# Feature products in groups of four over seven banks, and a few more unread products around a layer boundary

## The chip, the cores and the metric

The kernel runs as one program on all 8 cores of one Trainium2 chip, each core on its own batch element. A time is the device time of the slowest core in microseconds (us). TensorE (PE in the profile) does the matrix products, VectorE (DVE) and ScalarE (ACT) the elementwise work, GpSimd (POOL) some of it, SyncE (SP) issues transfers.
## The reference

Four graph layers are applied in turn to x (8 batch elements, 1024 nodes, 64 features) with one 1024x1024 adjacency matrix. Each is `x = x + layer(relu(layernorm(x)))`. What matters here:

```
# first layer: hypergraph attention, ends with a mix of two paths and x = x + mix
# second layer: three steps over the neighbours
v = h;  v[:, 0] = intervention_value
for _ in range(3):
    effects = adj @ v
    v = relu([v, effects] @ W1.T + b1) @ W2.T + b2
# third layer: 8 attention heads, joined, then one more attention
heads = [attention(h @ Wh[k]) + bh[k] for k in range(8)]     # each 1024 x 128
cat   = leaky_relu(concat(heads))                            # 1024 x 1024
out   = leaky_relu(attention(cat @ W_out) + b_out)
```

All arithmetic around the change is in fp32.

## The kernel before

Activations are kept transposed in pairs of node tiles: 128 rows are 64 features of even tiles above 64 features of odd tiles, 512 columns are nodes. Every engine has its own hand-written instruction list and executes it in order; semaphores order the engines against each other. The order of the work is thus the order in which the lines are written. PSUM is used as eight banks of 128x512 fp32, `bank[0]` to `bank[7]`.

**Unread products.** `unread(n, b)` (L181 to L183) issues n products of a 128x128 matrix of ones with itself into bank b. Nobody reads them. They stand in TensorE's list at places where it would otherwise wait. In the trace one fp32 product is two MATMUL records, so `x8` of L183 is four products.

**End of the first layer.** TensorE's list ends with `difference(3)` (L677), `back(2)`, `squared(range(2, 4))` (L218, part of a later layer's weights), `back(3)` (L685, a transpose that waits for VectorE's `mixed`) and `unread(5, 2)`. VectorE adds each result of `back` to x (L983) and takes statistics (L986). Then all engines meet in a barrier (L427), the semaphores are cleared, and they meet again (L103). Farther up, `unread(4, 6)` stands ahead of the branch `if_more` (L360) and of `gathered(5)` (L589).

**Start of the second layer.** TensorE multiplies some weights (L1077 to L1080), does `squared(range(4, 6))` (L218), waits for `iv`, which VectorE posts when the normalised input `hn` is complete (L1182), transposes `hn` (L187, four products), and does the last two `squared`. ScalarE copies the transposed input to `hT` (L211). TensorE then computes the first step's rows in two halves: `in_rows` (L1067) and the own term (L1106), and again. VectorE copies each half to `hn` (L1199), and then reduces the adjacency in eight long reductions (L1190), whose result `anyb` (L1209) TensorE waits for in the second step.

**Features and their sums, in the third layer.** There are `ITEMS` = 16 items: head h = i // 2, half par = i % 2. For each item TensorE multiplies a 64-row half of `OT` with the head's weights into a bank (L1672, 64 rows of the array, 128 columns). ScalarE adds the bias into `cat`, a ring of three (L1790). VectorE takes the leaky relu into `leaky`, a ring of four (L1848). TensorE sums it with `joined` (L1664, 128 rows, 64 columns of the array) into one half of bank 7. Two items that follow each other use different halves of the array, and their products run side by side. The order before is: features 0 to 3, sums 0 and 1, features 4 and 5, sums 2 and 3, and so on in twos; the banks are `i % 4`. `joined` waits for `leaky` of its item; VectorE waits before item i from 4 on for the pair of sums that frees its place in the ring; ScalarE waits for `leaky` of item i - 3.

Of the kernel before, what the change touches and what calls it, by code (L numbers as in the profile page):

```python
# [43 lines left out]
ACT = mybir.ActivationFunctionType  # L44
# [37 lines left out]
def half(par):  # L82
    return slice(par * F, (par + 1) * F)

def gnn_stack(nc, x, adj_t, adj_n, w0, w1, out):
# [18 lines left out]
    with life:  # L105
        ps = life.enter_context(nc.psum_tensor("ps", [P, 8, HALF], fp32))
        bank = [ps[:, i, :] for i in range(8)]
# [12 lines left out]
        w = columns(w1_s, W1_COLS)  # L120
# [60 lines left out]
        def unread(n, b):  # L181
            for _ in range(n):
                nc.tensor.matmul(bank[b][:, 0:P], ones[:, :], ones[:, :], start=True, stop=True)  # L183
# [31 lines left out]
        def squared(hs):  # L215

            for h in hs:
                mm = nc.tensor.matmul(bank[3][:, h * F:(h + 1) * F], wt[:, h, :], wt[:, h, 0:F],  # L218
                                      start=True, stop=True)
            return mm  # L220
# [206 lines left out]
        with nc.Block() as block:  # L427
# [74 lines left out]
            def _(eng):  # L502
# [59 lines left out]
                for j in range(T):  # L562
                    tt, par = divmod(j, 2)
# [60 lines left out]
                transpose_back(bank[5], deg4).then_inc(k_["deg_t"], 1)  # L624
                neighbours(4)
                neighbours(5)
                unread(4, 6)
                if_more(eng, need, more_tensor)
                gathered(5)
                eng.wait_ge(k_["deg_n"], 1)  # L630
                for j in range(T):
                    tt, par = divmod(j, 2)
# [48 lines left out]
                def back(tt):  # L681
                    eng.wait_ge(k_["mixed"], tt + 1)
                    if tt >= 2:
                        eng.wait_ge(k_["added"], tt - 1)
                    nc.tensor.transpose(bank[tt % 2][:, 0:P], mixT[:, columns_of(tt)], ident[:, :])\  # L685
                        .then_inc(k_["back"], 1)
# [18 lines left out]
                difference(3)  # L705
                back(2)
                squared(range(2, 4))
                back(3)
                unread(5, 2)

            @block.scalar
            def _(eng):
# [329 lines left out]
        OT = sb("OT", [P, HEADS, HALF], scope=l2)  # L1042
# [29 lines left out]
        with ExitStack():  # L1072
            @block.tensor
            def _(eng):
# [5 lines left out]
                nc.tensor.matmul(bank[6][:, 3 * P:4 * P], b2_rep[:, :], w["w1b"], start=True, stop=True)\  # L1080
                    .then_inc(v_["w12_p"], 1)
                squared(range(4, 6))
                eng.wait_ge(v_["iv"], 1)
                transpose_pairs(bank[4], hn).then_inc(ln["transposed"], 1)
                squared(range(6, HEADS)).then_inc(v_["squares"], 1)
# [486 lines left out]
        def taken(host, *sizes):  # L1572
            at = 0
            for size in sizes:
                yield host[:, at:at + size]
                at += size
        cat, leaky, U, Po, PTo = taken(picks[:, :].bitcast(fp32),
                                       3 * HALF, 4 * HALF, 2 * N, 2 * N, 2 * T * TT * P)
        cat, leaky, U, Po = (a.rearrange("p (i n) -> p i n", i=i) for a, i in ((cat, 3), (leaky, 4), (U, 2), (Po, 2)))
# [10 lines left out]
        ITEMS = 2 * HEADS  # L1590
# [51 lines left out]
        with ExitStack():  # L1642
# [14 lines left out]
            def _(eng):  # L1657
# [3 lines left out]
                def joined(i):  # L1661
                    h, par = divmod(i, 2)
                    eng.wait_ge(h_["leaky"], i + 1)
                    mm = nc.tensor.matmul(bank[7][half(par), :], w_out[:, h, :], leaky[:, i % 4, :],  # L1664
                                          start=h == 0, stop=h == HEADS - 1)
                    return mm
                eng.wait_ge(q_["ot_v"], STEPS)
                for i in range(ITEMS):
                    h, par = divmod(i, 2)
                    if i >= 4 and par == 0:  # L1670
                        eng.wait_ge(h_["biased"], i - 2)
                    nc.tensor.matmul(bank[i % 4], wh[half(par), h, :], OT[half(par), h, :],  # L1672
                                     start=True, stop=True).then_inc(h_["cat"], 1)
                    if i >= 3 and i % 2 == 1:
                        joined(i - 3)
                        joined(i - 2).then_inc(h_["joined"], 1)
                joined(ITEMS - 2)
                joined(ITEMS - 1).then_inc(h_["z"], 1)
                unread(4, 4)

                def scores(t):
# [101 lines left out]
            @block.scalar  # L1783
            def _(eng):
                for i in range(ITEMS):
                    h = i // 2
                    eng.wait_ge(h_["cat"], i + 1)
                    if i >= 3:
                        eng.wait_ge(h_["leaky"], i - 2)
                    nc.scalar.activation(cat[:, i % 3, :], bank[i % 4], ACT.Identity, bias=w["bh"][:, h:h + 1])\  # L1790
                        .then_inc(h_["biased"], 1)
                eng.wait_ge(h_["z"], 1)
                nc.scalar.activation(zT[half(0), :], bank[7][half(0), :], ACT.Copy).then_inc(h_["z_own"], 1)
                nc.scalar.activation(zo[half(1), 0:P], bank[7][half(0), 0:P], ACT.Copy).then_inc(h_["zo_first"], 1)
                nc.scalar.activation(zo[half(1), P:HALF], bank[7][half(0), P:HALF], ACT.Copy).then_inc(h_["zo"], 1)

                def weights(t):
                    eng.wait_ge(h_["top"], t + 1)
                    if t >= 2:
                        eng.wait_ge(h_["turned"], t - 1)  # L1800
                    nc.scalar.activation(Po[:, t % 2, :], U[:, t % 2, :], ACT.Exp, bias=ntop[:, t:t + 1],  # L1801
                                         accum_out=sum_o[:, t:t + 1]).then_inc(h_["weights"], 1)

                def turned(t):
                    eng.wait_ge(h_["turned"], t + 1)
                    nc.scalar.activation(PTo[:, t % 2, 0:4, t // 2, :], bank[4].rearrange("p (j n) -> p j n", j=4),
                                         ACT.Copy).then_inc(h_["turned_s"], 1)

                def sums_out(i):
                    eng.wait_ge(h_["values"], i + 1)  # L1810
                    cols = slice(2 * i * P, 2 * (i + 1) * P)
                    nc.scalar.activation(oT[:, cols], bank[7 - i][:, cols], ACT.Copy).then_inc(h_["oT"], 1)
                weights(0)
                for t in range(T):
                    if t + 1 < T:
                        weights(t + 1)
                    else:
                        sums_out(0)
                        nc.scalar.preload_act_table(ACT.Sqrt)
                    turned(t)  # L1820

                def rooted(i):
                    eng.wait_ge(e_["var"], (i + 1) * TT)
                    tiles = slice(i * TT, (i + 1) * TT)
                    nc.scalar.activation(ln_std[:, tiles], ln_two[:, tiles, 1], ACT.Sqrt, bias=eps_col[:, :])\
                        .then_inc(e_["rooted"], 1)

                def rows_ready(i):
                    eng.wait_ge(e_["turned"], i + 1)
                    cols = slice(2 * i * P, 2 * (i + 1) * P)  # L1830
                    nc.scalar.activation(hT3[:, cols], bank[4 + i][:, cols], ACT.Copy).then_inc(e_["ready"], 1)
                rooted(0)
                sums_out(1)
                rows_ready(0)
                rooted(1)
                rows_ready(1)
                need["scalar"] = flag(eng)
# [398 lines left out]
```

## Time and profile before

| | |
|---|---|
| median of 3 runs | 259.83 us (259.32 to 260.19) |
| the profiled execution | 259.9 us |
| its span on core 2, the slowest | 258.2 us |
| spans of all cores | 255.6 to 258.2 us |
| PE busy | 229.9 us (89%) |
| DVE busy | 168.8 us (65%) |
| ACT busy | 115.5 us (45%) |
| POOL busy | 33.9 us (13%) |

The span is the time from the first to the last instruction of one core; the time of an execution is 1.7 us longer than the span of its slowest core. Busy shares are averages over stages with different limits. Unless another core is named, rows are of core 2.

### The profile page before, as it was taken

The page shows a single profiled execution, that of the slowest core. Times are in us where ns is not written, and L with a number is a line of the kernel's source. Part 1 is how long each engine was busy: PE and PEld are TensorE (multiplying, and loading weights), DVE is VectorE, ACT ScalarE, POOL GpSimd, SP SyncE. Part 2 cuts the span into 40 slices and gives each one's busy share as a digit, 9 for nine tenths or more (in the row PEclk, how much of TensorE's full clock was granted, in tenths as well). Part 3 has the DMA queues.
Part 4 walks back from the last instruction along what each step waited for, and adds up shares of the span by engine and source line. Part 5 has one row for each costly group of instructions (what it writes and reads, how often), then busy time and mean ns, then how long its engine had stood idle before and what let it go on. Part 6 is the DMA issues. An engine that isn't in the chain of part 4 may idle for free.

```text
span 258.2 us, 6690 instructions; the slowest of 8 cores (255.6 to 258.2 us)
## 1 busy us (share of the span) xinstructions
PE 229.9 (89%) x2451; PEld 155.7 (60%) x2451; DVE 168.8 (65%) x439; ACT 115.5 (45%) x307; POOL 33.9 (13%) x64
## 2 busy tenths in 40 slices
PE   7969998699866999999999999998889997999980
PEld 7745355468755666666577787777732243678630
DVE  3675767358744799845995476888555558756632
ACT  2621250316243742416333469999535527654100
POOL 5410328337406000000000000000000000000000
PEclk9999599599996799999999999999999999999999
DMA  5999000000000990000000000000069400000001
GB/s 138 291 338 329 24 6 9 4 1 3 4 0 0 162 165 4 0 3 0 3 4 3 3 0 4 0 3 3 3 201 282 170 0 0 5 0 3 0 0 47
DMA packets 2057, 14.26 MB, mean 55 GB/s; under 512 B 224, under 2 KB 224, under 8 KB 736
## 3 DMA queue, kind: packets, MB, share of 16 engines
q1 hardware_dynamic: 1872, 11.64, 14.2%
q0 software_dynamic: 144, 2.10, 4.8%
q8 instruction: 23, 0.38, 0.6%
q14 instruction: 18, 0.15, 0.2%
HBM read 15.57 MB, written 0.26 MB: 61 GB/s over the span
## 4 chain that ended last, share of the span: by engine, by line
PE 48%; DVE 12%; issue 5%; ACT 3%; DVEq 0%; ACTq 0%
PE ps L1316 6%; PE ps L1091 6%; PE ps L1664 4%; DVE OT L1190 3%; PE ps L1712 3%; PE ps L1672 3%; PE ps L282 3%; PE ps L1283 3%; PE ps L1361 3%; PE ps L1344 3%; PE ps L1701 2%; PE ps L183 2%; DVE picks L1862 2%; ACT adjM L1464 2%; PE ps L1692 2%
## 5 line engine op out<-in xcount | busy, mean ns | idle before, releaser
L183 PE MATMUL ps<-ones 128*128 128x128 f32 x158 | 23.1, 293 | 2.3 <-POOL ones L444 1.6
L183 PEld LDWEIGHTS ps<-ones 128*128 128x128 f32 x158 | 20.9, 205 | 4.4 <-issue 4.3
L1464 ACT ACTIVATE adjM<-ps,nmax 128x128 f32<-128x128 f32 x64 | 22.5, 376 | 0.0
L1091 PE MATMUL ps<-adjT,hn 128*64 128x256 f32 x192 | 21.6, 381 | 0.0
L1091 PEld LDWEIGHTS ps<-adjT,hn 128*64 128x64 f32 x192 | 13.5, 137 | 7.5 <-issue 1.0
L1848 DVE SCALAR_TENSOR_TENSOR picks<-picks 128x512 f32<-128x512 f32 x16 | 10.3, 687 | 8.8 <-ACT picks L1790 8.8
L1316 PE MATMUL ps<-picks,p 128*64 128x376 bf16 (+1 forms) x192 | 14.8, 312 | 0.0
L1790 ACT ACTIVATE picks<-ps,w_s 128x512 f32<-128x512 f32 x16 | 10.0, 684 | 10.4 <-PE ps L1672 10.4
L1464 ACT ACTIVATION_READ_ACCUMULATOR adjM<-ps,nmax 128x1 f32 x64 | 13.9, 217 | 0.0
L480 POOL TENSOR_TENSOR dd<-dd,beta 128x640 f32<-128x640 f32 x8 | 10.9, 1370 | 22.0 <-DVE beta L930 12.8
L1316 PEld LDWEIGHTS ps<-picks,p 128*64 128x64 bf16 x192 | 10.8, 110 | 3.5 <-issue 0.3
L1361 PE MATMUL ps<-ident,adjM 128*128 128x128 f32 x64 | 10.0, 280 | 3.2 <-DVE adjM L1547 3.2
L487 POOL TENSOR_TENSOR ee<-ee,wgt 128x640 f32<-128x640 f32 x8 | 11.1, 1396 | 9.7 <-DVE ee L924 9.1
L1539 DVE TENSOR_REDUCE nmax<-ps 128x4 f32<-128x512 f32 x16 | 10.9, 686 | 2.2 <-PE ps L1350 2.2
L1547 DVE TENSOR_TENSOR adjM<-adjM,rz 128x512 f32<-128x512 f32 x16 | 11.1, 692 | 1.7
L1664 PE MATMUL ps<-picks,w_s 128*64 128x512 f32 x32 | 11.0, 609 | 1.3 <-DVE picks L1848 1.3
L282 PE MATMUL ps<-adjT,hWi 128*64 128x512 f32 x32 | 11.4, 823 | 0.0
L1473 ACT ACTIVATE adjM<-ps 128x512 f32<-128x512 f32 x16 | 9.6, 599 | 3.5 <-PE ps L1361 3.4
L1801 ACT ACTIVATE picks<-picks,ntop 128x1024 f32<-128x1024 f32 x8 | 9.2, 1146 | 4.2 <-DVE ntop L1866 4.1
L589 PEld LDWEIGHTS ps<-G,sel 64*128 64x128 bf16 x240 | 7.8, 96 | 5.0 <-issue 4.9
L1862 DVE CUSTOM_DVE_ANT_0 picks<-ps,adj 128x1024 f32<-128x1024 f32 x8 | 9.8, 1224 | 1.2 <-DVE tick L1860 0.5
L1701 PE MATMUL ps<-ident,picks 128*128 128x128 f32 x64 | 8.6, 278 | 1.8 <-DVE picks L1871 1.3
(330 smaller groups left out, 482.9 us busy)
## 6 DMA issues: line engine op xcount, KB each, us to landing
adjT<-adj_t SPq DMA_DIRECT2D x8, 1024.0 KB, 13.4
adj<-adj_n POOLq DMA_DIRECT2D x1, 2048.0 KB, 16.4
w_s<-w SPq DMA_DIRECT2D x1, 1701.0 KB, 23.0
w_s<-w SPq DMA_DIRECT2D x1, 704.5 KB, 7.9
w_s<-w SPq DMA_DIRECT2D x1, 257.0 KB, 3.7
xs<-x SPq DMA_DIRECT2D x1, 256.0 KB, 3.0
out<-adj SPq DMA_DIRECT2D x1, 256.0 KB, 3.7
```

Source lines behind the costliest of these rows:

```text
L183: nc.tensor.matmul(bank[b][:, 0:P], ones[:, :], ones[:, :], start=True, stop=True)
L282: mm = nc.tensor.matmul(dst[half(par), :], src[:, q, :], adjT[:, q, par * HALF:(par + 1) * HALF], start=q == 0, stop=q == T - 1)
L480: nc.gpsimd.tensor_tensor(dd[:, t % RING, :, :], dd[:, t % RING, :, :], beta[:, t, :].unsqueeze(2).to_broadcast([P, SLOTS, F]), ALU.mult)\
L487: nc.gpsimd.tensor_tensor(ee[:, t, :, :], ee[:, t, :, :], wgt[:, t, :].unsqueeze(2).to_broadcast([P, SLOTS, F]), ALU.mult)\
L1091: mm = nc.tensor.matmul(hid_in[a][half(par), :], hn[:, q, :], adjT[:, q, at:at + HALF // 2], start=False, stop=q == T - 1, skip_group_chec ...
L1316: mm = nc.tensor.matmul(bank[u % 6][half(par), 0:8 * cap], part[:, q, :], Sel[:, g0, 0:cap, :], start=q == q0 and j == 0, stop=q == q1 - 1 ...
L1361: mm = nc.tensor.transpose(bank[4 + par][:, i * P:(i + 1) * P], Pb[:, s % 2, par, i, :], ident[:, :])
L1464: nc.scalar.activation(Pb[:, s % 2, par, i, :], bank[2 * (s % 2) + par][:, i * COLS:(i + 1) * COLS], ACT.Exp, bias=top_g[:, s, par, i:i + ...
L1547: nc.vector.tensor_tensor(Pb[:, s % 2, par, :, :], Pb[:, s % 2, par, :, :], rz[:, s, par, :].unsqueeze(2).to_broadcast([P, WIDE, COLS]), A ...
L1664: mm = nc.tensor.matmul(bank[7][half(par), :], w_out[:, h, :], leaky[:, i % 4, :], start=h == 0, stop=h == HEADS - 1)
L1701: mm = nc.tensor.transpose(bank[4 + j // 4][:, j % 4 * P:(j % 4 + 1) * P], Po[:, t % 2, j * P:(j + 1) * P], ident[:, :])
L1862: nc.vector.tensor_tensor_reduce(U[:, t % 2, :], ps[:, b:b + 2, :].rearrange("p a n -> p (a n)"), adj16[:, t, :], 1.0, -3.0e38, ALU.mult, ...
```

## The change

Four counts of unread products are changed: 4 becomes 3 ahead of `gathered(5)`; 3 are new ahead of `back(3)`; 5 become 6 behind it; 6 are new in the second layer, ahead of the wait for `iv`. The features and sums are issued in groups of four: features 0 to 7, sums 0 to 3, features 8 to 11, sums 4 to 7, and so on, with sums 8 to 15 at the end. The features go to banks `i % 7`, and the wait for `biased` follows the new banks. The number of feature products and sums, their shapes, and the work of the other engines stay as they are.

```diff
@@ first layer, TensorE
                 neighbours(4)
                 neighbours(5)
-                unread(4, 6)
+                unread(3, 6)
                 if_more(eng, need, more_tensor)
                 gathered(5)
@@ end of the first layer, TensorE
                 squared(range(2, 4))
+                unread(3, 2)
                 back(3)
-                unread(5, 2)
+                unread(6, 2)
@@ start of the second layer, TensorE
                 squared(range(4, 6))
+                unread(6, 7)
                 eng.wait_ge(v_["iv"], 1)
                 transpose_pairs(bank[4], hn).then_inc(ln["transposed"], 1)
@@ features and sums, TensorE
-                for i in range(ITEMS):
+
+                def features(i):
                     h, par = divmod(i, 2)
-                    if i >= 4 and par == 0:
-                        eng.wait_ge(h_["biased"], i - 2)
-                    nc.tensor.matmul(bank[i % 4], wh[half(par), h, :], OT[half(par), h, :],
+                    if i >= 6 and par == 0:
+                        eng.wait_ge(h_["biased"], i - 5)
+                    nc.tensor.matmul(bank[i % 7], wh[half(par), h, :], OT[half(par), h, :],
                                      start=True, stop=True).then_inc(h_["cat"], 1)
-                    if i >= 3 and i % 2 == 1:
-                        joined(i - 3)
-                        joined(i - 2).then_inc(h_["joined"], 1)
-                joined(ITEMS - 2)
-                joined(ITEMS - 1).then_inc(h_["z"], 1)
+                for i in range(4):
+                    features(i)
+                for first in range(0, ITEMS, 4):
+                    for i in range(first + 4, min(first + 8, ITEMS)):
+                        features(i)
+                    for i in range(first, first + 4, 2):
+                        joined(i)
+                        joined(i + 1).then_inc(h_["joined" if i + 2 < ITEMS else "z"], 1)
                 unread(4, 4)
@@ features, ScalarE
-                    nc.scalar.activation(cat[:, i % 3, :], bank[i % 4], ACT.Identity, bias=w["bh"][:, h:h + 1])\
+                    nc.scalar.activation(cat[:, i % 3, :], bank[i % 7], ACT.Identity, bias=w["bh"][:, h:h + 1])\
                         .then_inc(h_["biased"], 1)
```

On TensorE, around the boundary of the first two layers, the list before reads as follows, from `difference(3)` to the transposes of `hn` (here one row is one product, with its count; `w_s` is a tile of weights, `ones` the matrix of the unread products).

```order
L677 MATMUL ps<-th_g,w_s 64x128 x2
L685 MATMUL ps<-ident,mixT 128x128
L218 MATMUL ps<-w_s 128x64 x2
L685 MATMUL ps<-ident,mixT 128x128
L183 MATMUL ps<-ones 128x128 x5
L427 UNCONDITIONAL_BRANCH
```

And with the change, from the same product on. Its three new unread products stand ahead of the last transpose, and there is one more behind it.

```order
L677 MATMUL ps<-th_g,w_s 64x128 x2
L685 MATMUL ps<-ident,mixT 128x128
L218 MATMUL ps<-w_s 128x64 x2
L183 MATMUL ps<-ones 128x128 x3
L685 MATMUL ps<-ident,mixT 128x128
L183 MATMUL ps<-ones 128x128 x6
L427 UNCONDITIONAL_BRANCH
```

Behind the barrier, on TensorE too, the list with the change has six unread products between the first two `squared` and the transposes, where before L218 is followed by L187 at once.

```order
L1081 MATMUL ps<-w_s,b_rep 128x128
L218 MATMUL ps<-w_s 128x64 x2
L183 MATMUL ps<-ones 128x128 x6
L187 MATMUL ps<-ident,hn 128x128 x4
L218 MATMUL ps<-w_s 128x64 x2
```

TensorE's features (L1672) and sums (L1664) before, from the first on.

```order
L1672 MATMUL ps<-OT,w_s 128x512 x4
L1664 MATMUL ps<-picks,w_s 64x512 x2
L1672 MATMUL ps<-OT,w_s 128x512 x2
L1664 MATMUL ps<-picks,w_s 64x512 x2
L1672 MATMUL ps<-OT,w_s 128x512 x2
L1664 MATMUL ps<-picks,w_s 64x512 x2
```

And all of them with the change, where the lines are L1675 and L1666. Between two groups of sums there are four features in place of two, and the sums come in fours.

```order
L1675 MATMUL ps<-OT,w_s 128x512 x8
L1666 MATMUL ps<-picks,w_s 64x512 x4
L1675 MATMUL ps<-OT,w_s 128x512 x4
L1666 MATMUL ps<-picks,w_s 64x512 x4
L1675 MATMUL ps<-OT,w_s 128x512 x4
L1666 MATMUL ps<-picks,w_s 64x512 x8
```

## Rows read from the trace of the kernel before

**Rows 1.** The page's granted clock, in 40 equal slices of the span.

```profile
PEclk9999599599996799999999999999999999999999
```

**Rows 2.** The cores: span and mean granted clock.

```profile
core 2: 258.2 us, clock 0.959
...
core 5: 257.1 us, clock 0.948
```

**Rows 3.** The chain that ended last, 81 to 96 us: start, duration, work.

```profile
81.28 1.09 PE ps L187 x4
...
83.21 1.20 PE ps L1067 x4
84.40 0.85 PE ps L1106 x2
85.26 0.87 PE ps L1067 x4
...
86.22 0.42 DVE hn L1199
86.64 9.03 DVE OT L1190 x8
```

**Rows 4.** Busy time of the engines in three stretches, granted clock, DMA share, GB/s.

```profile
76.70:78.10 1.40, 0.00 (x0) 0.01 (x1) 0.00 (x0) 0.00 (x0) 0.02 (x1) 1.00 0.00 0
...
79.65:81.28 1.63, 0.00 (x0) 0.03 (x1) 1.46 (x7) 0.09 (x1) 1.63 (x7) 0.59 0.00 0
...
79.96:86.78 6.82, 5.41 (x20) 4.56 (x20) 2.35 (x9) 4.12 (x8) 2.57 (x7) 0.50 0.41 77
```

**Rows 5.** The same chain later, where the granted clock is 1.00.

```profile
104.18 0.64 PE ps L1067 x4
104.82 0.43 PE ps L1106 x2
105.26 0.44 PE ps L1067 x4
...
153.56 0.64 PE ps L1361 x4
...
184.96 0.89 PE ps L183 x8
```

**Rows 6.** The barrier, line 427: durations in ns, first and last start.

```profile
L427 PEldq DRAIN  x1: 1380/1380/1380, 75.3 to 75.3; - x1
L427 DVEq DRAIN  x1: 17/17/17, 76.5 to 76.5; - x1
```

**Rows 7.** The same line on core 5.

```profile
L427 PEldq DRAIN  x1: 2545/2545/2545, 73.5 to 73.5; - x1
L427 DVEq DRAIN  x1: 17/17/17, 74.8 to 74.8; - x1
```

**Rows 8.** Timeline of TensorE: start, duration, work, idle before.

```profile
44.09 1.05 PE L589 MATMUL ps<-G,sel 64*128 64x64 bf16 x30 [0.89 <-issue]
...
75.28 0.30 PE L685 MATMUL ps<-ident,mixT 128*128 128x128 f32 x1 [0.83 <-DVE xs L983]
...
188.01 1.99 PE L1672 MATMUL ps<-OT,w_s 64*128 64x512 f32 x8
```

**Rows 9.** The chain that ended last, 192 to 208 us.

```profile
192.47 1.06 PE ps L1672 x4
193.53 1.01 PE ps L1664 x4
...
195.60 1.42 PE ps L1664 x4
...
206.53 1.66 PE ps L1664 x4
```

**Rows 10.** Timeline of VectorE in the same stretch.

```profile
189.99 2.50 DVE L1848 SCALAR_TENSOR_TENSOR picks<-picks 128x512 f32<-128x512 f32 x4 [2.00 <-ACT picks L1790]
...
205.69 1.29 DVE L1848 SCALAR_TENSOR_TENSOR picks<-picks 128x512 f32<-128x512 f32 x2 [0.77 <-ACT picks L1790]
```

## The prediction

> **What bounds the kernel now.** I read the page first. Its row of the granted clock shows where TensorE ran at half speed: a dip around the 13th and 14th of 40 slices, that is from about 78 to 90 us, and nothing below full clock in the slices behind it [rows 1]. The slices are too coarse for a price, so I took windows around that dip. TensorE is idle for the whole of 76.70 to 78.10, across the barrier, and again from 79.65 to 81.28, where it waits for VectorE's normalised input. At 79.96 its clock falls to 0.5, and it stays there for 6.82 us [rows 4]. It was at full clock during the first of these pauses, and fell after the second had begun. The other cores have about the same mean clock [rows 2], so this is no accident of core 2.
>
> Does the slow clock cost time there? The chain of work says so: from 81.28 to 86.22 it goes through the transposes, ScalarE's copy (the gap from 82.37 to 83.21) and three pieces of TensorE's work, and then through VectorE for 9 us [rows 3]. Whatever comes earlier at 86.22 moves VectorE's eight reductions, and with them all that follows. The later pieces with the same work at full clock are shown for comparison [rows 5].
>
> Then I read the features. Here the chain is TensorE nearly all the way: a pair of features takes 1.06 us and a pair of sums 1.01 us, but every other pair of sums takes 1.42 [rows 9]. The 0.41 us in between is the second sum of the pair waiting for its leaky relu, since the order in twos brings TensorE to the sums just before VectorE has the second item. At the end there is one more wait, and a last pair of sums of 1.66 us that starts its two products apart.
>
> **The change, part by part.**
>
> *Features and sums.* Work of all engines stays; only TensorE's order moves. Sixteen features are eight pairs. The first four products took 1.99 us [rows 8], so eight take 3.98, and TensorE is at the first sums at 188.01 + 3.98 = 191.99. VectorE then has items 0 to 2 ready and item 3 at 189.99 + 2.50 = 192.49 [rows 10], before the second pair of sums needs it. A group of four sums costs 2 x 1.01 = 2.02, a group of four features 2 x 1.06 = 2.12 [rows 9]. From 191.99 on come sums, features, sums, features, sums: 3 x 2.02 + 2 x 2.12 = 10.30, so the last four sums could start at 202.29.
>
> Is VectorE in time? Its ring has four places, so items 12 to 15 start when the first pair of the sums before them is over, at 202.29 - 1.01 = 201.28, or 201.4 with the step from engine to engine (about 0.1). Four items take 2.50 [rows 10], so it ends at 203.9. In each group it has 1.01 + 2.12 = 3.13 us from there to the next sums and needs about 2.6, so only the last group waits. There the end goes as it does now: VectorE ends its last item at 205.69 + 1.29 = 206.98 and the sums end at 206.53 + 1.66 = 208.19, that is 1.21 later [rows 9, 10]. With the change that is 203.9 + 1.2 = 205.1. **The term is -3.1 us.** ScalarE's ring of three never decides: biased(7) needs leaky(4), which VectorE finishes well ahead of it. Its bounds: if each pair of sums still lost 0.41, 8 x 0.41 = 3.3 of waits would come back and the gain would be about nothing; if no wait were left at all, the sums would end at 202.29 + 2.02 = 204.3, a gain of 3.9.
>
> *Unread products at the boundary.* One costs 0.89 / 4 = 0.22 us at full clock [rows 5]. The three ahead of the last transpose take 0.67 us, inside the 0.83 us in which TensorE waits there [rows 8]: they cost nothing, and if that pause were gone they would cost 0.67. The sixth one behind it is not free. In the barrier TensorE's drain ends at 75.3 + 1.38 = 76.7, VectorE's at 76.5 [rows 6]: TensorE already comes last, so one more product makes the barrier **0.22 us later**.
>
> The six in the second layer start when the first `squared` end, at 79.65 + 0.22, and take 1.34 us: until 81.2. The transposes behind them wait for `hn` until 81.28 + 0.22 = 81.5. So at full clock they are covered, with 0.3 us to spare. At half clock they are not; see the first rival.
>
> *What the clock gives back.* With these products the pause of 1.63 us is filled, the first one of 1.40 stays. I expect the clock to stay at 1.0 over both. The activity behind 76.7 is then one pause between two stretches of work, and the same trace holds full clock after pauses of that kind: the one of 0.83 with work around it did not lower it [rows 4, 8]. At full clock the chain from 81.28 is 0.64 for the transposes, 0.84 for ScalarE's copy and the steps around it, then 0.64, 0.43 and 0.44 [rows 3, 5]: 2.99 in place of 86.22 - 81.28 = 4.94. **The term is -1.95 us**, and it reaches VectorE's reductions whole. Its bounds are the two rivals on the clock, +1.2 and -3.4.
>
> Here the Trainium skill has a rule: "TensorE: Matmul & The Clock Gate", section Terms, prices a stretch of reduced clock at its length times the clock that is missing. For 6.82 us at half clock that is 3.4 us, and the sum by it would be 1.5 us lower than mine. The row has TensorE busy for only 5.41 of the 6.82 us [rows 4], and 1.4 us of that (5.41 less 4.01 for the four pieces of the chain [rows 3]) is `squared` and the last own term, which the chain does not pass.
>
> *Ahead of the branch.* One unread product less, 0.22 us. TensorE idles 0.89 us before `gathered(5)` behind it, put down to nothing else's release [rows 8]: it is the step over the branch, which may move up with its start. Between 0 and -0.22; I take -0.1, as other engines are in between.
>
> **The sum**: -3.1 + 0.22 - 1.95 - 0.1 = -4.9 us. The profiled execution took 259.9, within 0.1 of the median of 259.83, and its span is 258.2. So the span comes to 253.3 and the time to **255.0 us**.
>
> Core 5 shows the other pattern: its drain in the barrier took 2.55 us and ended at 76.0, 1.2 us behind VectorE's [rows 7], since its clock fell before its last transpose. There the three new products stand in the stretch before, and if they hold its clock, it gains that 1.2 too. It is 1.1 us shorter already [rows 2], so it doesn't set the time.
>
> **The rivals.**
>
> *The clock falls all the same, on the slowest core.* For it: a pause of 1.4 us remains, cores differ in when their clock falls, and the slowest of eight counts. Then the six products cost 0.445 each: they run until about 82.5, the transposes at half clock until 83.6, and the chain at half clock (0.84, 1.20, 0.85, 0.87) until 87.4, 1.2 us later than now. The time is 259.9 - 3.1 - 0.1 + 1.2 = 257.9. If the denser work brings the clock back before the rows are computed, as half clock does not last for ever, the three pieces cost 1.51: 83.6 + 0.84 + 1.51 = 86.0, and the time is 256.5. Chance 0.20 together.
>
> *The sums still wait in every pair.* If VectorE's items came behind each sum as they do now in every second pair, the features would give about nothing: 258.1. Against it: 3.13 us for 2.6 us of work per group. Chance 0.06, with halves of it at 256.5.
>
> *The whole price of the slow clock comes back*, by a chain that fills every moment of it: 6.82 x 0.5 = 3.4 in place of 1.95 [rows 4], 253.5 us. That is the page's rule, above. Against it: ScalarE's copy and VectorE's steps don't run by that clock. Chance 0.06.
>
> *Slower than before: the ring of four starves the sums.* In groups of four VectorE may not begin a group before the first pair of sums of the last one is done. Were its four items to take longer than 3.13 us, TensorE would wait for the excess three times, and for the whole at the end. To lose the 4.9 us of gain it needs 1.2 us of excess in each of four places, over 1.08 us per item where the rows have 2.50 / 4 = 0.63 [rows 10]. At 1.2 us per item the excess is 4 x (4.8 - 3.13) = 6.7 and the time 255.0 + 6.7 = 261.7. It decides from a doubling of VectorE's item. Chance 0.02.
>
> **How the numbers follow.** My forecast has 0.63; 0.03 is left for what I don't see. Measurements of this kernel tell about 0.3% (0.8 us) from no change. The range takes in the uncertain 0.3 us of each term, the full use of both bounds below (253.6) and most of the case in which the clock falls and comes back early (257.1). Only the far ends, 257.9 and above, stay out, with about 0.15, and less than 0.05 below. Faster: 0.95; within 0.3%: 0.03; slower: 0.02.
>
> **What would show each step.** The granted clock of core 2 is 1.0 from 76 to 90 us, and the chain from the transposes to VectorE's copy takes 3.0 us in place of 4.9. TensorE's drain in the barrier ends 0.2 us later behind VectorE's than now. Pairs of sums show 1.01 each, without 1.42, from the first features to the last sum 17.1 us in place of 20.2. All of it is wrong if the clock still dips in slices 13 and 14, or if another place, shifted against the clock's own timing, loses full speed.

## The result, and the profile after

The changed kernel takes **252.72 us** (252.42 to 253.33, four executions), beside 260.01 us (259.32 to 260.67, four executions) for the kernel before on the same chip. The ratio is 0.9723 with a 95% interval of 0.9691 to 0.9755: 7.2 us less. In some executions the cores of one die run at a lower clock and the time is some per cent longer; the times, ratios and intervals given here leave those out. The forecast was 255.0 with a range down to 253.6: the direction was right, and the gain was undersized by 2.3 us. The rest of this document finds where these came from.

The page after first: its head, its row of the granted clock, and the busy times.

```profile
span 251.6 us, 6725 instructions; the slowest of 8 cores (246.9 to 251.6 us)
PE 226.8 (90%) x2469; PEld 156.6 (62%) x2469; DVE 168.5 (67%) x439; ACT 115.3 (46%) x307; POOL 33.9 (13%) x64
PEclk9999599689999999999999999999999999999999
```

The dip in slices 13 and 14 is gone [rows 1]. The dips ahead of it, at about 25 and 46 us on this core, are still there; the prediction priced the one in slices 13 and 14 alone. Busy times of VectorE and ScalarE are those of before; TensorE's fell by 3.1 us, less than the time did. Slowest is now core 7, and the cores are farther apart than before [rows 2]:

```profile
core 3: 246.9 us, clock 0.988
...
core 7: 251.6 us, clock 0.970
```

**The boundary.** The windows of core 7 in the barrier, behind it, and over the wait for `hn` (columns as in [rows 4]) show full clock over both pauses. In the barrier TensorE is idle as before; in the wait for `hn` it is busy for 1.46 of 1.70 us:

```profile
76.30:77.60 1.30, 0.00 (x0) 0.00 (x0) 0.00 (x0) 0.00 (x0) 0.00 (x0) 1.00 0.00 0
77.60:79.40 1.80, 1.72 (x15) 1.75 (x16) 1.45 (x10) 0.88 (x3) 1.76 (x5) 1.00 0.00 0
79.40:81.10 1.70, 1.46 (x14) 1.29 (x13) 1.48 (x6) 0.00 (x0) 1.70 (x7) 1.00 0.00 0
```

The chain behind them (start, duration, work) answers to [rows 3]. From the start of the transposes (L187) to VectorE's copy (L1201) it takes 83.97 - 80.84 = 3.13 us, where it took 4.94; 2.99 was forecast. TensorE's rows have the durations of full clock [rows 5].

```profile
80.84 0.64 PE ps L187 x4
...
81.57 0.61 ACT hT L211
82.31 0.68 PE ps L1068 x4
82.99 0.43 PE ps L1108 x2
83.42 0.46 PE ps L1068 x4
...
83.97 0.42 DVE hn L1201
```

In the barrier TensorE's drain ends at 74.7 + 1.6 = 76.3, 0.4 us behind VectorE's; it was 0.2 [rows 6]. That is the sixth product:

```profile
L427 PEldq DRAIN  x1: 1602/1602/1602, 74.7 to 74.7; - x1
...
L427 DVEq DRAIN  x1: 17/17/17, 75.9 to 75.9; - x1
```

**The features.** The chain of core 7 from the first feature product to VectorE's copy of the sums answers to [rows 9]:

```profile
185.75 3.70 PE ps L1675 x16
189.45 1.96 PE ps L1666 x8
191.41 1.92 PE ps L1675 x8
193.33 1.87 PE ps L1666 x8
195.19 1.92 PE ps L1675 x8
197.11 1.87 PE ps L1666 x8
198.98 0.10 issue
199.07 2.86 PE ps L1666 x8
...
202.03 0.12 DVE zT L1857
```

There is no pair that waits but in the last group. And a group of four takes 1.92 or 1.87 us, where twice the price of a pair before, 1.06 and 1.01, would be 2.12 and 2.02. The reader should stop here: same products, same clock, same shapes, and less time.

**The account by stages**, slowest core to slowest core (core 2 before, core 7 after), in us from one mark in the trace to the next:

| stage | before | after | change |
|---|---|---|---|
| start to the degree transposes ahead of the branch | 39.59 | 39.09 | -0.50 |
| to VectorE's first use of the neighbour sums behind it (L1012 before) | 13.16 | 12.87 | -0.29 |
| to the start of `back(3)` | 22.53 | 22.65 | +0.12 |
| from it over the barrier, to the first product of layer two | 2.81 | 3.03 | +0.22 |
| to the end of VectorE's `hn` | 3.05 | 3.05 | 0 |
| to the end of the second copy of the step's rows (L1199, now L1201) | 5.51 | 3.70 | -1.81 |
| to the first feature | 101.37 | 101.35 | -0.02 |
| to VectorE's copy of the sums | 20.28 | 16.28 | -4.00 |
| to the end | 49.95 | 49.54 | -0.41 |

Together -6.7 us, which is the difference of the two spans; the two profiled executions differ by 6.6 (259.9 and 253.33), the medians by 7.3. Two terms carry it. Of the others the barrier's +0.22 is the sixth product; the rest differ from core to core and run to run.

### The profile page after: what moved, and what is told of

It is laid out like the page before. It is cut to its first block, busy times and chain, and to the rows that moved or that the text cites. A ratio compares the mean times of both kernels' runs of the same rounds, so it can differ in the third digit from the quotient of the medians.

```text
span 251.6 us, 6725 instructions; the slowest of 8 cores (246.9 to 251.6 us)
## 1 busy us (share of the span) xinstructions
PE 226.8 (90%) x2469; PEld 156.6 (62%) x2469; DVE 168.5 (67%) x439; ACT 115.3 (46%) x307; POOL 33.9 (13%) x64
## 2 busy tenths in 40 slices
DMA packets 2058, 14.28 MB, mean 57 GB/s; under 512 B 224, under 2 KB 224, under 8 KB 736
## 4 chain that ended last, share of the span: by engine, by line
PE 48%; DVE 12%; issue 5%; ACT 2%; DVEq 0%; ACTq 0%
PE ps L1318 6%; PE ps L1093 6%; DVE OT L1192 4%; PE ps L1666 3%; PE ps L1718 3%; PE ps L1675 3%; PE ps L282 3%; PE ps L1285 3%; PE ps L1363 3%; PE ps L1346 3%; PE ps L1707 2%; PE ps L183 2%; DVE picks L1868 2%; ACT adjM L1466 2%; PE ps L1698 2%
## 5 line engine op out<-in xcount | busy, mean ns | idle before, releaser
L183 PE MATMUL ps<-ones 128*128 128x128 f32 x176 | 25.4, 290 | 2.3 <-POOL ones L444 1.6
L183 PEld LDWEIGHTS ps<-ones 128*128 128x128 f32 x176 | 22.9, 203 | 4.4 <-issue 4.3
L648 PEld LDWEIGHTS ps<-ident,ee 128*64 128x64 f32 x160 | 9.8, 143 | 0.9 <-issue 0.6
## 6 DMA issues: line engine op xcount, KB each, us to landing
xs<-x SPq DMA_DIRECT2D x1, 256.0 KB, 2.6
out<-adj SPq DMA_DIRECT2D x1, 256.0 KB, 2.9
```

## The experiments

Line numbers shift by up to four between these kernels; L1675 and L1666 are the features and the sums after, L183 the unread products, L187 the transposes of `hn`, L633 the products of the degrees behind `gathered(5)`. "Before" was run beside each and gave 260.0 to 260.4 us.

### The features' order alone

The kernel before with the order, banks and wait of the features as changed; the four counts as before.

```diff
+                for i in range(4):
+                    features(i)
+                for first in range(0, ITEMS, 4):
+                    for i in range(first + 4, min(first + 8, ITEMS)):
+                        features(i)
+                    for i in range(first, first + 4, 2):
+                        joined(i)
+                        joined(i + 1).then_inc(...)
```

> Only the new order of features and sums, with the old counts of unread products. If the features give what the two profiles show between the first feature and VectorE's copy of the sums (20.3 us before, 16.3 with the change), the time falls by 4.0 us against the kernel before, to about 256.0. My prediction's term was 3.1, which would give 256.9. If the grouping pays only together with the clock, less than 3.

It took 256.0 us, ratio 0.9829 [0.9804, 0.9854]: -4.4 us. The stage from the first feature to the copy took 16.29 us on every core. So the features give 4.0 us by themselves, and nothing of the boundary is needed for it.

### The four counts alone

```diff
-                unread(4, 6)
+                unread(3, 6)
...
+                unread(3, 2)
                 back(3)
-                unread(5, 2)
+                unread(6, 2)
...
+                unread(6, 7)
```

> Only the four counts of unread products, with the old order of features and sums. If gains add up, this gives the rest of the 7.3 us: 3.3 us, about 256.7. My prediction's terms for these edits were -1.95 + 0.22 - 0.1 = -1.8 us, which would give 258.2. In the profile the clock should stay at full speed from 75 to 90 us on most cores, and the stretch from the input row of VectorE (iv) to its second copy of the rows should take 3.7 us in place of 5.5.

256.9 us, 0.987 [0.985, 0.989]: -3.4 us. With the run above it makes -7.8, against -7.2 for both, which is within the intervals. The barrier took 3.03 and the stage behind `hn` 3.70 us on every core, as in the full change. That is -1.81 + 0.22 = -1.6 us; something else gave the rest.

### One product less ahead of the branch, alone

```diff
-                unread(4, 6)
+                unread(3, 6)
```

> Only three in place of four unread products ahead of the branch. Theory A: the missing 1.5 us are here, since TensorE is let over the branch earlier and its code arrives at a better point: 1 to 1.5 us faster. Theory B (my prediction): at most 0.2 us faster, no difference that can be measured; the missing part then comes from the clock at the end of the first layer, on cores whose clock fell before the last transpose.

259.18 us, 0.9955 [0.9938, 0.9972]: -1.2 us for one product of 0.22 us. TensorE's timeline of core 0 there (idle before in brackets):

```profile
44.28 0.32 PE L633 MATMUL ps<-ident,rdeg 128*64 128x128 f32 x1
46.34 1.76 PE L633 MATMUL ps<-ident,rdeg 128*64 128x128 f32 x14 [1.74 <-issue]
```

The same place in the kernel before, core 2:

```profile
47.18 1.98 PE L633 MATMUL ps<-ident,rdeg 128*64 128x128 f32 x16 [2.04 <-issue]
```

A pause of about 2 us that is put to no releaser stands ahead of these products in both. Now one record, half a product, is done ahead of it. Measured from the degree transposes, on all eight cores, TensorE's queue is at the branch after 0.03 us in place of 0.61, and the pause ends after 6.65 to 7.44 us in place of 7.23 to 7.88. So what stands behind the pause comes about half a microsecond earlier, more than the product itself takes. The larger part goes with the clock. Windows of core 0:

```profile
46.30:49.70 3.40, 3.35 (x20) 2.65 (x21) 2.54 (x5) 1.29 (x3) 1.79 (x2) 0.50 0.03 7
49.70:53.00 3.30, 3.30 (x50) 2.92 (x46) 2.04 (x3) 0.75 (x2) 1.17 (x2) 1.00 0.01 2
```

and of core 4 of the kernel before:

```profile
46.20:53.04 6.84, 5.80 (x31) 3.48 (x33) 2.78 (x6) 2.03 (x3) 2.47 (x2) 0.50 0.02 4
```

Before, three cores, the slowest three of them, spent 6.8 us at half clock here and needed 12.8 to 13.3 us from the degree transposes to VectorE's use of the sums. With one product less none of the eight had the long stretch, and the slowest core needed 11.3, 1.9 less. Some of this was given back: the clock now fell ahead of the barrier, at 70 to 74 us, on all cores, and the barrier took 3.4 to 3.8 us in place of 2.81.

Eight cores of one execution could be chance; the profiles of all kernels of this document say it is not. With four unread products ahead of the branch 17 of 40 cores had the long stretch (five kernels), with three products 4 of 64 (eight kernels), and the slowest of eight cores sets the time. How the earlier end of the pause leads to the shorter stretch is not shown.

### Each end of the boundary alone

First only the six products in the second layer:

```diff
                 squared(range(4, 6))
+                unread(6, 7)
```

> The kernel before with only the six unread products at the start of the second layer. Theory 'both ends are needed': the stretch across the barrier is as thin as before, so the clock still falls on most cores at or before 80 us, and then these six products stand at half clock ahead of the transposes (0.445 us each): 0 to 1.2 us slower than before. Theory 'the second pause alone decides': the clock holds on the cores where it fell at 80 us, and the time falls by 1.5 to 1.8 us. My prediction counted both ends as one and said nothing on this.

259.29 us, 0.9971 [0.9949, 0.9994]: -0.8 us. Cores 0, 1 and 7 held full clock and took 3.70 us behind `hn`; cores 4 and 6 fell at 79.5 to 79.9 and took 4.6; cores 2, 3 and 5 had fallen at 70.5 to 72.4, ahead of the barrier, and took 6.23, which is 0.7 more than without the six. Core 3 shows why, with a window of its slow stretch and TensorE's timeline in it:

```profile
71.50:81.70 10.20, 8.77 (x42) 8.50 (x40) 3.62 (x20) 1.34 (x4) 4.45 (x12) 0.50 0.10 18
```

```profile
77.42 2.87 PE L183 MATMUL ps<-ones 128*128 128x128 f32 x12
80.08 1.06 PE L187 MATMUL ps<-ident,hn 128*128 128x128 f32 x4
```

The six products (x12 records) take 2.87 us at half clock and the transposes stand behind them in order. This is the first rival's mechanism.

Then only the end of the first layer:

```diff
+                unread(3, 2)
                 back(3)
-                unread(5, 2)
+                unread(6, 2)
```

> The kernel before with only the edits at the end of the first layer: three unread products ahead of the last transpose and six in place of five behind it. Theory 'both ends are needed': the fall at 72 to 74 us is gone on cores that showed it (they gain about 1 us at the barrier), the fall at about 80 us stays, the barrier is 0.22 us later, and so the slowest core, which fell at 80, is 0.2 us slower: within 0.3% of the kernel before. Rival: the end of the layer alone keeps the clock, then 1.5 us faster.

260.0 us, 1.0007 [0.998, 1.0034]: nothing. The clock fell on every core between 76.8 and 83.1 us, for example on core 3:

```profile
79.60:86.40 6.80, 5.07 (x21) 4.56 (x20) 2.16 (x10) 3.87 (x9) 2.97 (x9) 0.50 0.38 70
```

and the stage behind `hn` took 4.9 to 5.5 us. What holds the clock in the changed kernel is both ends together, not the one that fills the longer pause. The barrier took 3.03 us on all cores, and none showed the pattern of [rows 7] any more (3.8 to 4.0 before).

### Doubled cover, and the margin at the boundary

Three variants of the changed kernel. Twelve products in the second layer:

```diff
-                unread(6, 7)
+                unread(12, 7)
```

> The changed kernel with twelve unread products in place of six at the start of the second layer. They are ahead of the transposes in TensorE's list, and TensorE waits only 0.25 us there in the changed kernel. If an unread product costs its 0.22 us once its cover is gone, six more cost 1.34 - 0.25 = 1.1 us: about 253.8. If TensorE's clock were still at risk there and the products held it, the loss would be smaller.

253.9 us, 0.9756 [0.9727, 0.9786], 1.2 us above the change. Where the clock held, the stage behind `hn` took 4.61 us, 0.91 more for six more products of 0.22 each: about 0.4 of their 1.3 us is still covered. On cores 2 and 6 it fell nevertheless, at 79.7 and 76.8 us (6.24). Core 3:

```profile
76.08 2.90 PE L183 MATMUL ps<-ones 128*128 128x128 f32 x24
78.81 0.60 PE L187 MATMUL ps<-ident,hn 128*128 128x128 f32 x4
```

The sixth product behind the last transpose taken away again:

```diff
-                unread(6, 2)
+                unread(5, 2)
```

> The changed kernel with five unread products behind the last transpose in place of six. The barrier is then 0.22 us earlier. Theory 'the sixth product is needed': on some cores the clock falls at 76 to 77 us for one slow stretch, which costs those about 0.8 us, so the slowest core gains nothing: 252.7 to 253.3. Rival: the clock has room there, and it is 0.2 us faster.

253.09 us, 0.9728 [0.9708, 0.9747]: no difference to the change. The barrier is back at 2.81 us on all cores, so the product costs its 0.22; but on cores 2 and 5 the clock now falls at 77.0 and 75.9 us (4.61 and 4.90 us behind `hn`). What it costs and what it guards are about equal.

Four products ahead of the branch, as before the change:

```diff
-                unread(3, 6)
+                unread(4, 6)
```

> The changed kernel with four unread products ahead of the branch again. With theory A of the earlier run (the edit ahead of the branch is worth 1.2 us by itself, since TensorE restarts 0.6 us earlier behind it and the slow stretch at 46 us is 3.4 instead of 6.8 us long on the slowest cores) it loses that again: about 253.9, and the profile shows a slow stretch of 6.8 us at 46 on some core, with 12.8 us or more from the transposes of the degrees to VectorE's use of the neighbour sums. If that edit only pays where the end of the layer is unchanged, no difference.

The ratio is 0.9848 [0.9821, 0.9876], by which the time is 0.9848 x 260.39 = 256.4 us: 3.7 above the change, by the ratios 3.2, and at least 2 more than the 1.2 of the single edit. It rests on three executions (256.2 to 256.5). In its profile four cores needed 12.9 to 13.3 us around the branch, against one core after, and all four then lost full clock at 79.5 to 80.1, though they came to the last `back(3)` only 0.1 to 0.6 us later than core 7 after, which held it. Core 1, with the short stretch, lost it at 76.7. Core 0:

```profile
80.10:83.50 3.40, 3.40 (x18) 3.33 (x16) 1.34 (x6) 0.53 (x1) 2.54 (x7) 0.50 0.00 0
```

```profile
79.59 2.43 PE L183 MATMUL ps<-ones 128*128 128x128 f32 x12
81.81 1.06 PE L187 MATMUL ps<-ident,hn 128*128 128x128 f32 x4
```

The stage behind `hn` is 4.56 us there. So the boundary's margin is thin. That its loss follows from the edit 35 us earlier is likely and not shown: in the kernel with the ring of eight, further down, core 4 had the long stretch too, came to `back(3)` as late (75.1 us, against 74.7 to 75.2) and held full clock. The rest of this profile's loss, 1.4 us, is in the tail (51.0 us from the copy to the end, against 49.5). It is the store of the result, far from the edit. The rows of the store give its size and the time from its issue to its landing, here and on core 7 after:

```profile
out<-adj SPq DMA_DIRECT2D x1, 256.0 KB, 4.8
```

```profile
out<-adj SPq DMA_DIRECT2D x1, 256.0 KB, 2.9
```

Two products there:

```diff
-                unread(3, 6)
+                unread(2, 6)
```

> The changed kernel with two unread products ahead of the branch in place of three. In the step from four to three TensorE's sequencer came to the branch 0.6 us earlier and the pause behind it ended 0.6 us earlier. Theory 'each product ahead of the branch delays the code behind it': again 0.2 to 0.6 us earlier. Theory 'the step from four to three moved the border between two pieces of code, once': no difference to the changed kernel, or slower if the clock at 45 us is lost for longer. Either is within 0.3% of the changed kernel unless the clock's slow stretch changes its length.

253.38 us, 0.9734 [0.9707, 0.976]: no further gain. The pause ends no earlier (6.4 to 7.3 us from the degree transposes), and one core of eight still had the long stretch (12.24 us).

### Pairs without a wait

This asks what a group of four saves. The changed kernel, with the seven banks, but six features ahead and then sums and features in pairs: VectorE is well ahead, and the kind of product changes 11 times, not 5 (13 before the change).

```diff
-                for i in range(4):
+                for i in range(6):
                     features(i)
-                for first in range(0, ITEMS, 4): ...
+                for first in range(0, ITEMS, 2):
+                    joined(first)
+                    joined(first + 1).then_inc(...)
+                    for i in range(first + 6, min(first + 8, ITEMS)):
+                        features(i)
```

> The changed kernel, but features and sums in pairs again, six features ahead, over the seven banks: no sum waits for its leaky relu until the end, but TensorE changes between features and sums 11 times in place of 5. Theory 'a change of kind costs': a pair is 0.85 us and each change 0.18 us, so a pair of features and a pair of sums take 2.07 us together, and six more changes cost 1.0 us, less what the last sums no longer wait: 0.2 to 0.8 us slower than the changed kernel. Theory 'only the waits counted' (the prediction's 1.06 and 1.01 are what a pair costs in any order): the stage takes as long as with groups of four or less.

253.85 us, 0.9771 [0.9737, 0.9806]. The stage took 17.51 us on every core, 1.23 more than in fours. In its time that is 1.1 us above the change, which the intervals alone would not tell apart; the stage does. The chain of core 0:

```profile
182.93 2.85 PE ps L1675 x12
...
187.39 1.06 PE ps L1675 x4
188.45 1.01 PE ps L1666 x4
...
196.73 1.87 PE ps L1666 x8
...
198.69 1.66 PE ps L1666 x4
```

Alternating pairs cost 1.06 and 1.01 with no wait at all. So these prices, which I took for those of a pair, hold a change of kind. Four and four cost 1.92 + 1.87 = 3.79 with two changes; the same eight products in pairs cost 2 x 2.07 = 4.14 with four. A change is 0.35 / 2 = 0.18 us, and a second pair of the same kind 0.86. The stage as a whole gives a little more: 1.23 us, and 0.2 by which its last group waits less, for six changes are 0.24 each.

### A ring of eight for the leaky relus

What is left is the last group's 2.86 us. Its cause by the prediction is the ring of four.

```diff
+        leaky = picks[:, :].bitcast(fp32)[:, 7 * HALF:15 * HALF].rearrange("p (i n) -> p i n", i=8)
...
-                                          leaky[:, i % 4, :]
+                                          leaky[:, i % 8, :]
...
-                    if i >= 4:
-                        eng.wait_ge(h_["joined"], (i - 4) // 2 + 1)
+                    if i >= 8:
+                        eng.wait_ge(h_["joined"], (i - 8) // 2 + 1)
```

> The changed kernel with a ring of eight places for leaky in place of four. In the changed kernel the last four sums start one by one behind VectorE, whose last items had to wait for a place: the last eight sums take 1.87 us for four and then 2.86. If the ring is the cause, the last eight sums take 3.7 us in all, and the stage ends 1.0 us earlier: about 251.7 against 252.7 (1.0 us faster than the changed kernel). If VectorE itself is the limit and not its places, no gain.

**251.94 us, 0.9671 [0.9653, 0.9689]: the best version, ahead of both kernels.** The stage takes 15.31 us on all cores, 0.97 less, and on core 4 the last two groups are one:

```profile
195.62 1.92 PE ps L1676 x8
197.53 3.85 PE ps L1667 x16
201.47 0.12 DVE zT L1858
```

A last run added to it seven unread products in place of four far ahead of the branch, and three more ahead of a wait in front of it, to fill the pauses of the dips at 25 and 46 us.

```diff
-                unread(4, 7)
+                unread(7, 7)
...
+                unread(3, 6)
```

> The kernel with the ring of eight, and two more groups of unread products in the first layer: seven in place of four ahead of the wait at 13 us, and three ahead of the wait at 16 us, where TensorE is idle for 0.87 and 0.75 us. If they shorten or remove the slow stretches at 15 to 17 us on some cores without being late themselves, up to 0.8 us faster than with the ring alone (251.9). Rival: the slow stretch at 25 us is what the slowest cores have in common, and these products do not reach it: no difference, or 0.2 us slower.

The ratio is 0.9756 [0.9712, 0.9799], worse than with the ring alone, but it rests on two executions (252.8 and 255.1). Its profiled execution has a clock of 0.81 on cores 0 to 3 from 188 to 252 us, far from the edit, and its length says nothing. Core 0:

```profile
190.00:250.00 60.00, 56.39 (x348) 31.93 (x344) 34.46 (x93) 22.44 (x41) 0.00 (x0) 0.81 0.09 27
```

The stretch ahead of it does say something. With the ring alone the clock fell at 25 to 27 us on all eight cores, and on three of them at 16.5 to 16.9 too. With the added products seven cores had no fall before 43 us and came to the degree transposes after 36.5 to 37.6 us, in place of 38.7 to 40.5. So the early dips can be closed. Core 4 kept the dips at 25 and 46 us, came there after 39.6, and one such core of eight is enough to hold back the whole; whether the kernel gets faster by it stays open.

## Why the prediction was right or wrong

*The waits of the sums went, as forecast, and the last group waits as forecast.* VectorE's last item ends at 200.73 on core 7 and the sums at 201.93, 1.20 later; 1.2 was forecast. That this last wait is the ring's was shown by the ring of eight, which took it away. The rival in which they still wait in every pair is refuted, and so is the one of a starved ring: VectorE keeps its 0.63 us per item.

*The size of the features' term was wrong: -3.1 forecast, -4.0 measured, beyond the bound of -3.9.* The mis-sized step is "a group of four sums costs 2 x 1.01, a group of four features 2 x 1.06". These were rows of alternating work. From the first feature to the start of the last group it gave 14.28 us; 13.32 were measured. The hint was in a row that I used: the first four features before took 1.99, not 2.12 [rows 8]. The run with pairs shows what the price holds beside the products: 0.18 to 0.24 us for each change from features to sums or back. The Trainium skill states what may be behind it: "TensorEngine Tiling (Array Packing)", Key Properties, has it that changing the tiling mode drains the TensorE. Features use 64 rows of the array and sums 64 columns, so the runs agree with it; the drain itself is seen in no trace. Eight changes fewer are at least 8 x 0.18 = 1.4 us, of which the sum of the prediction held only part.

*The clock's term had the right size: -1.95 forecast, -1.81 measured.* In the changed kernel's profile the pause of 1.4 us that stayed did not lower it. But the prediction put this down to filling the second pause alone, and there it was wrong: with the six products alone five of eight cores still lost full clock, and two of these, cores 4 and 6, had core 2's pattern. The products at the end of the first layer are needed on such cores too. The six products ran inside the wait with 0.25 us to spare on core 2 (0.3 forecast):

```profile
75.80 1.56 PE L183 MATMUL ps<-ones 128*128 128x128 f32 x12
77.60 0.63 PE L187 MATMUL ps<-ident,hn 128*128 128x128 f32 x4 [0.25 <-DVE hn L1184]
```

*The whole price of the slow clock* did not come back. By the rule of the Trainium skill, length times missing clock ("TensorE: Matmul & The Clock Gate", section Terms), 3.4 us were due and 1.8 came: the trace disagrees for a stretch whose chain lies partly on ScalarE and VectorE. That the time fell to that rival's 253.5 and below is owed to the other terms.

*The clock falls all the same* did not happen in the changed kernel's profile: no core was below full clock from 52.4 to 244.4 us. But its mechanism is real (six products at half clock ahead of the transposes: 6.23 us in the run of the second layer's products alone), and with one product more ahead of the branch five of eight cores lost full clock again. In the kernel with pairs, whose boundary is that of the changed kernel, core 1 lost it too, at 77.0 us. A chance of 0.2 was not too much.

*The sixth product costs 0.22 us*: right, shown by taking it away (3.03 to 2.81). *The three ahead of the last transpose cost nothing*: right as to the price. That they hold the clock on the cores of [rows 7] was named, and their gain there of up to 1.2 us too: 3.8 to 4.0 came down to 3.03, of which 0.22 is the sixth product.

*Ahead of the branch: -0.1 with bounds 0 and -0.22 was wrong*; alone it gave -1.2. I put the step over the branch into the pause of 0.89 us [rows 8], and bounded the term by the product's own duration. What failed is that bound. The prediction also passed over what comes next: the longer pause of 2.04 us stands one piece of work later, and behind it comes the slow stretch of slice 8, which [rows 1] show. With one product less the pause ends about half a microsecond earlier and the stretch is mostly the short one. In the full change it is worth about as much: features -4.0, boundary -1.6, branch -1.2 make -6.8, within the interval of the -7.2 measured. In the one profiled execution core 7 still had the long stretch,

```profile
45.50:52.30 6.80, 5.89 (x32) 4.40 (x33) 2.88 (x6) 2.03 (x3) 2.47 (x2) 0.50 0.01 4
```

so the stage gave only 0.29 there. The other seven cores, with no long stretch, needed 9.9 to 11.8 us.

The range failed for the same reason twice: both bounds below were drawn as "all of what I see removed", and what a change removes without being a wait (a change of kind, a slow stretch elsewhere) lies below that. Nor does the lower end of 253.6 follow from the bounds that it names. With -3.9 for the features and -0.22 ahead of the branch the sum is 254.1; with -3.4 for the clock as well it is 252.6. That would have held the measured time, but by luck, through a gain of the clock that did not come.

## What to carry to other kernels

Take the price of an instruction from a row in which its neighbours are those that it will have after the change; a price from alternating work holds the changes, and a different grouping saves them even with no wait. When work is put in to hold TensorE's clock, look at the whole row of the granted clock and at every pause of the stretch, fill both sides, and price the filler at half clock as well, since it stands ahead of real work in order. And never bound an edit of the order by its own duration where a slow stretch lies behind it.

## What the runs showed of the hardware

- Before, TensorE paused for 1.4 and for 1.6 us at the boundary, with 1.5 us of work between, and on the five cores that came there at full clock it fell at 78.1 to 80.4 us [rows 4]. With only the second pause filled three of eight cores held full clock, with only the work ahead of the first none. With both, in the four kernels that have all four counts as changed, 31 of 32 did.
- A change between products of 64 rows and of 64 columns costs 0.18 to 0.24 us at full clock: a second pair of one kind takes 0.86 us, where alternating pairs take 1.06 and 1.01.
- Behind the branch TensorE pauses for about 2 us with no releaser. Over the profiles of all these kernels it ends 7.2 to 8.3 us from the degree transposes with four unread products ahead of the branch, 6.4 to 7.4 with three, and 6.4 to 7.3 with two: the step comes once.
- The half-clock stretch behind that pause lasts 3.4 or 6.8 us, or is absent. It lasted 6.8 on 17 of 40 cores with four products ahead of the branch, on 4 of 64 with three and on 1 of 8 with two. A core with the long one needed 12.2 to 13.6 us from the degree transposes to VectorE's use of the sums, the others 9.4 to 12.7.
- From VectorE's copy to the end took 50.6 to 51.2 us on some cores of five of these kernels, and 49.3 to 50.0 on all others but the four at a clock of 0.81. The difference is the store of the result: its 256 KB landed 4.4 to 5.0 us after the issue on those cores and after 2.8 to 3.7 on the others. Why it is late there is not shown.
